# A recommender's embedding gathers from a DRAM copy with the last row repeated, with new orders of work

**Trace summary.** How to read it: one execution, slowest core, us unless ns; L and a number is a source line. 1 busy time by engine, 2 the same in 40 slices (tenths; PEclk the granted TensorE clock), 3 DMA queues, 4 the chain that set the end, 5 groups by cost and what they waited for, 6 DMA issues and landing times. The chain is left out here.

```text
span 941.0 us, 11922 instructions
## 1 busy us (share of the span) xinstructions
PE 796.4 (85%) x3583; PEld 632.2 (67%) x3583; DVE 582.5 (62%) x1735; ACT 512.4 (54%) x974; POOL 470.7 (50%) x451
## 2 busy tenths in 40 slices
PE   4777677989887887979878888888879999999996
PEld 0455555767676765767757676666768788888884
DVE  6465564846665674737474746575578855666668
ACT  2484664746564654646374646474657744444441
POOL 6767366556563656464555555565620024444442
PEclk9888889999997999797998988999999999999999
DMA  9999445353343336142425251424425521111100
GB/s 240 164 167 94 13 43 24 41 45 21 43 22 37 22 41 23 36 23 37 21 40 20 40 41 18 45 20 40 22 36 176 205 67 46 46 45 45 45 0 1
DMA packets 26233, 50.69 MB, mean 54 GB/s; under 512 B 10413, under 2 KB 10669, under 8 KB 26208
## 3 DMA queue, kind: packets, MB, share of 16 engines
q0 software_dynamic: 13344, 13.71, 28.1%
q1 hardware_dynamic: 10128, 27.97, 9.3%
q10 hardware_dynamic: 2736, 8.71, 2.4%
HBM read 41.96 MB, written 8.40 MB: 54 GB/s over the span
## 5 line engine op out<-in xcount | busy, mean ns | idle before, releaser
L495 POOL DMA_INDIRECT xb<-in_L_rec_emb_table,idx x416 | 401.9, 966 | 289.5 <-issue 129.6
L530 PE MATMUL acc<-w_hi,x_hl 128*128 128x512 f32 x416 | 184.5, 443 | 50.9 <-DVE x_hl L1092 40.2
L532 PE MATMUL acc<-w_hi,x_hl 128*128 128x512 f32 x416 | 174.9, 420 | 6.1 <-issue 6.1
L531 PE MATMUL acc<-w_lo,x_hl 128*128 128x512 f32 x416 | 173.8, 418 | 3.6 <-issue 3.5
L530 PEld LDWEIGHTS acc<-w_hi,x_hl 128*128 128x128 f32 x416 | 84.5, 203 | 75.2 <-DVE x_hl L1092 42.2
L514 POOL TENSOR_TENSOR raw_lo<-raw_lo,raw_hi 128x1024 f32<-128x1024 f32 x14 | 33.5, 2392 | 163.3 <-ACT raw_lo L978 156.2
L532 PEld LDWEIGHTS acc<-w_hi,x_hl 128*128 128x128 f32 x416 | 84.6, 203 | 27.6 <-issue 7.8
L530 PE MATMUL acc<-w_hi 128*128 128x512 f32 x256 | 101.2, 395 | 0.0
L532 PE MATMUL acc<-w_hi,w_lo 128*128 128x512 f32 x256 | 100.0, 391 | 0.0
L531 PE MATMUL acc<-w_lo,w_hi 128*128 128x512 f32 x256 | 99.6, 389 | 0.0
L779 ACT CAST g_still<-x_hl 64x384 fp32r<-64x384 f32 (+1 forms) x128 | 97.5, 762 | 2.4
(11 more groups left out here) (119 smaller groups left out, 1361.3 us busy)
## 6 DMA issues: line engine op xcount, KB each, us to landing
raw_lo<-in_L_rec_W SPq DMA_DIRECT2D x26, 512.0 KB, 4.5
h_scratch<-h_row ACTq DMA_DIRECT2D x16, 512.0 KB
raw_hi<-h_scratch SPq DMA_DIRECT2D x16, 512.0 KB, 3.6
xb<-in_L_rec_emb_table,idx POOLq DMA_INDIRECT x416
raw_hi<-in_L_rec_W SPq DMA_DIRECT2D x6, 512.0 KB, 5.3
raw_hi<-in_L_rec_b SPq DMA_DIRECT2D x1, 512.0 KB, 4.2
raw_hi<-in_L_rec_ln_g SPq DMA_DIRECT2D x1, 512.0 KB, 5.2
raw_hi<-in_L_rec_ln_b SPq DMA_DIRECT2D x1, 512.0 KB, 6.0
```

The lines of the kernel that those rows point to most:

```text
L495: nc.gpsimd.indirect_dma_start(out=xb[:, f * DIM:(f + 1) * DIM], out_offset=None, in_=emb, in_offset=bass.IndirectOffsetOnAxis(ap=idx[:, p ...
L530: nc.tensor.matmul(o, a, w, start=first, stop=False)
L531: nc.tensor.matmul(o, a, v, start=False, stop=False)
L532: return nc.tensor.matmul(o, b, w, start=False, stop=last)
```

**Old kernel.**

- median of 3 runs: 942.99 us (942.07 to 943.0)
- the profiled execution: 943.07 us, span 941.0 us
- TensorE busy: 796.4 us (85%)
- VectorE busy: 582.5 us (62%)
- ScalarE busy: 512.4 us (54%)
- GpSimd busy: 470.7 us (50%)
- granted TensorE clock, mean: 0.929
- gathers: 416 indirect DMAs: 28.1% of 16 DMA engines
- weights and other loads, 27.97 MB: 9.3% of 16 DMA engines

**Computes.**

```python
cont_emb = emb_table[:CONT_FIELD][None, :, :] * conts[:, :, None]
cate_emb = emb_table[cates]
cc = jnp.concatenate([cont_emb, cate_emb], axis=1)      # [2048, 39, 64]
gram = jnp.einsum('bfd,bgd->bfg', cc, cc)
pairs = gram[:, ROWS, COLS]                             # 741 pairs of 39 fields
X = jnp.concatenate([cont_emb.reshape(B, -1), cate_emb.reshape(B, -1), pairs], axis=1)
X = relu(layernorm(X @ W1 + b1, ln1_g, ln1_b))          # W1 is 3237 x 1024
X = relu(layernorm(X @ W2 + b2, ln2_g, ln2_b))          # W2 is 1024 x 1024
logit = sigmoid(X @ Wout + bout)
```

**Modification.** Tile 0 gathers from the table with a bound: its indices are clamped to 12,500 rather than 12,499, ScalarE first fills the target with the table's last row, and rows out of bounds are not fetched. In the meantime the table is copied to a DRAM scratch tensor in four parts behind k-tile 6 of W1, and its last row is stored there once for each of 128 partitions. From tile 1 on, the gathers read this copy, and an index beyond the table goes to the partition's own row. v 3 to v 5 are loaded behind k-tiles 9 to 11. The second assignment of STEADY goes, so that the first holds; FIRST and SECOND are new, and so are the orders of ScalarE and VectorE in the first two tiles. The gather of zero-padding rows of W1 becomes a plain load, and some small tiles share memory.

```diff
 V_FIRST = (V_TILES - 1, 0, 1, 2)
-V_BEHIND = {3: 3, 6: 4, 9: 5}
+V_BEHIND = {9: 3, 10: 4, 11: 5}
+TABLE_BEHIND = 6
 V_LAST = 5
 IN_FLIGHT = 4
+COPIES = 4
+COPY_ROWS = VOCAB // COPIES
+COPY_RUN = 25
 
 
 STEADY = (0, "own 1", 1, 2, 3, "factor prev", 4, "own 2", "late prev", 13, 14, "own 3", 15, 16, 17, 18, 5,
           "gram 0", 6, "gram 1", 7, "gram 2", 8, "gram 3", 9, 10, "next 0", 11, 12)
-FIRST = (V_TILES - 1, 0, 1, 2)
-V_BEHIND = {3: 3, 6: 4, 9: 5}
-V_LAST = 5
-IN_FLIGHT = 4
-
-
-STEADY = (0, "own 1", 1, 2, 3, "factor prev", 4, "own 2", "late prev", 13, 14, "own 3", 5, 15, 16, 17, 18, 6, 7,
-          "gram 0", 8, "gram 1", 9, "gram 2", 10, "gram 3", 11, "next 0", 12)
-FIRST = (0, 1, 2, 3, "own 1", 4, 5, 6, "v 4", "own 2", 7, 8, "v 5", "own 3", 9, 10, "gram 0", "gram 1", 11,
+FIRST = (0, 1, 2, 3, "own 1", 4, 5, 6, "own 2", "v 3", 7, 8, "v 4", "own 3", "v 5", 9, 10, "gram 0", "gram 1", 11,
          "gram 2", "gram 3", "next 0", 12)
 SECOND = (0, 1, 2, 3, "factor prev", "own 1", "late prev", 13, 4, 14, 5, 15, 6, "own 2", 16, 17, 18, 7, "own 3", 8, 9,
-          "gram 0", 10, "gram 1", "gram 2", "gram 3", 11, "next 0", 12)
+          "gram 0", "gram 1", 10, "gram 2", "gram 3", 11, "next 0", 12)
 LAST = (0, "own 1", 1, 2, 3, "factor prev", 4, "own 2", "late prev", 13, 14, 15, "own 3", 16, 17, 18, 5,
         "gram 0", 6, "gram 1", 7, "gram 2", 8, "gram 3", 9, 10, 11, "factor", 12)
...
-            (PART_PAD + even, left - even, row + even)]
+            (PART_PAD + even, left - even, row + even), (PART, PART_PAD - PART, PAIR_ROW0)]
...
-    return np.zeros((P, FK), np.int32)
+    return np.arange(VOCAB, VOCAB + P, dtype=np.int32).reshape(P, FK)
 
 
 def build(nc, conts, cates, emb, W1, b1, g1, be1, W2, b2, g2, be2, Wout, bout, rows, out):
+    table = nc.dram_tensor("table_scratch", (VOCAB + P, DIM), F32, kind="Internal").ap()
...
         idx_all = sb("idx_all", [P, TILES * CATE], U32)
-        idx = sb("idx", [P, 2, CATE], U32)
-        rows_sb = sb("rows_sb", [P, FK], U32)
+        idx = idx_all[:, 0:2 * CATE].rearrange("p (x f) -> p x f", x=2)
+        rows_sb = sb("rows_sb", [P, FK], I32)
+        limit = sb("limit", [P, FK])
+        last_row = sb("last_row", [P, DIM])
...
+            sp.dma_start(last_row[:, :], emb[VOCAB - 1:VOCAB, :].to_broadcast([P, DIM])).then_inc(last_row_in, 16)
...
-            loads = [(v_rows(n), n * P, v_rows_in[n]) for n in V_FIRST]
+            def v_load(n):
+
+                return v_rows(n), W1[n * P:n * P + v_rows(n).shape[0], :], v_rows_in[n]
+
+            def table_copy(n):
+
+                part = slice(n * COPY_ROWS, (n + 1) * COPY_ROWS)
+                runs = [t[part, :].rearrange("(a r) d -> a (r d)", r=COPY_RUN) for t in (table, emb)]
+                return runs[0], runs[1], table_in[n]
+
+            loads = [v_load(n) for n in V_FIRST]
             for k in range(EK):
-                loads.append((raw_lo[k][:, :], (CONT + 2 * k) * DIM, w1_in[k]))
+                row = (CONT + 2 * k) * DIM
+                loads.append((raw_lo[k][:, :], W1[row:row + P, :], w1_in[k]))
                 if k in V_BEHIND:
-                    n = V_BEHIND[k]
-                    loads.append((v_rows(n), n * P, v_rows_in[n]))
+                    loads.append(v_load(V_BEHIND[k]))
+                if k == TABLE_BEHIND:
+                    loads += [table_copy(n) for n in range(COPIES)]
             sp.dma_start(raw_lo[EK + FT][PART - 1:PART, :], b1.unsqueeze(0)).then_inc(b1_in, 16)
             for s, row in feature_tiles():
-                loads.append((raw_lo[EK + s][:, :], row, w1_in[EK + s]))
-            for n, (to, row, landed) in enumerate(loads):
+                loads.append((raw_lo[EK + s][:, :], W1[row:row + P, :], w1_in[EK + s]))
+            for n, (to, of, landed) in enumerate(loads):
+                if n == 2 * IN_FLIGHT:
+                    sp.wait_ge(last_row_in, 16)
+                    sp.dma_start(table[VOCAB:VOCAB + P, :], last_row[:, :]).then_inc(last_rows_in, 16)
                 if n >= IN_FLIGHT:
                     sp.wait_ge(loads[n - IN_FLIGHT][2], 16)
-                sp.dma_start(to, W1[row:row + to.shape[0], :]).then_inc(landed, 16)
+                sp.dma_start(to, of).then_inc(landed, 16)
             for at_row, n, row in mixed_tile():
                 sp.dma_start(raw_lo[EK + FT][at_row:at_row + n, :], W1[row:row + n, :]).then_inc(w1_in[EK + FT], 16)
...
-            def rows_under_zeros():
-
-                nc.gpsimd.indirect_dma_start(
-                    out=raw_lo[EK + FT][PART:PART_PAD, :], out_offset=None, in_=W1,
-                    in_offset=bass.IndirectOffsetOnAxis(ap=rows_sb[0:PART_PAD - PART, 0:1], axis=0),
-                ).then_inc(w1_pad, 16)
...
-                    if not first:
+                    if first:
+                        pool.wait_ge(filled, g + 1)
+                    else:
                         pool.wait_ge(trans_ready, NG * (x - 1) + g + 1)
                         stands_alone(pool)
                     for f in range(2 * a, 2 * b):
                         if tied:
                             progress(x, f)
-                        nc.gpsimd.indirect_dma_start(
-                            out=xb[:, f * DIM:(f + 1) * DIM], out_offset=None, in_=emb,
-                            in_offset=bass.IndirectOffsetOnAxis(
-                                ap=idx[:, par, f:f + 1], axis=0),
-                        ).then_inc(gathered[g], 16)
+                        to = xb[:, f * DIM:(f + 1) * DIM]
+                        at_row = bass.IndirectOffsetOnAxis(ap=idx[:, par, f:f + 1], axis=0)
+                        if first:
+                            done = nc.gpsimd.indirect_dma_start(out=to, out_offset=None, in_=emb, in_offset=at_row,
+                                                                bounds_check=VOCAB - 1, oob_is_err=False)
+                        else:
+                            done = nc.gpsimd.indirect_dma_start(out=to, out_offset=None, in_=table, in_offset=at_row)
+                        done.then_inc(gathered[g], 16)
 
             gather(0, 0, first=True)
+            for n in range(COPIES):
+                pool.wait_ge(table_in[n], 16)
+            pool.wait_ge(last_rows_in, 16)
             gather(1, 1)
-            pool.wait_ge(rows_in, 16)
-            rows_under_zeros()
             with pool.Fori(0, (TILES - 2) // 2) as i:
                 for u in range(2):
                     gather(2 * i + (2 + u), u, tied=True)
...
             for n in V_FIRST:
                 v_product(n)
-            v_product(3)
             pe.wait_ge(setup_done, 1)
             transpose_group(0, 0, first=True)
...
-                elif what in ("v 4", "v 5"):
+                elif what in ("v 3", "v 4", "v 5"):
...
-                    act.wait_ge(w1_pad, 16)
...
+            def fill(g):
+
+                a, b = GROUPS[g]
+                to = xb[:, 2 * a * DIM:2 * b * DIM].rearrange("p (f d) -> p f d", d=DIM)
+                nc.scalar.copy(to, last_row[:, :].unsqueeze(1).to_broadcast([P, 2 * (b - a), DIM])).then_inc(filled, 1)
+
+            act.wait_ge(last_row_in, 16)
+            for g in range(NG):
+                fill(g)
             w1_hi_parts(0, 1, 2, 3)
             split_group(0, 0)
-            w1_hi_parts(4, 5, 6)
+            w1_hi_part(4)
+            act.wait_ge(setup_done, 1)
+            gram_copies(0, 0)
+            w1_hi_parts(5, 6)
             split_group(0, 1)
-            act.wait_ge(setup_done, 1)
-            still_copies(0, 0)
+            gram_copies(0, 1)
             w1_hi_part(7)
-            move_copies(0, 0)
-            w1_hi_part(8)
 
...
             def first_tile():
 
                 split_group(0, 2)
-                gram_copies(0, 1)
-                w1_hi_part(9)
+                w1_hi_part(8)
                 gram_copies(0, 2)
-                w1_hi_part(10)
+                w1_hi_parts(9, 10)
                 split_group(0, 3)
                 gram_copies(0, 3)
                 w1_hi_part(11)
@@ -891,7 +913,7 @@
                 w1_hi_part(12)
                 copy_v()
                 split_group(1, 0)
-                w1_hi_parts(13, 14, 15)
+                w1_hi_parts(13, 14, 15, 16, 17, 18)
                 factor_hi(0)
                 split_group(1, 1)
                 late_features_hi(0)
@@ -902,9 +924,7 @@
             def second_tile():
 
                 gram_copies(1, 1)
-                w1_hi_part(16)
                 split_group(1, 2)
-                w1_hi_parts(17, 18)
                 gram_copies(1, 2)
                 split_group(1, 3)
...
-                dve.wait_ge(idx_step, 7)
+                dve.wait_ge(idx_step, 8)
...
                 dve.wait_ge(idx_step, n + 3)
-                TS(to.bitcast(I32), f, 0.0, float(VOCAB - 1), ALU.max, ALU.min).then_inc(count, 1)
-
-            index_chain(0, 0, CATE, idx[:, 0, :], idx_done)
-            index_chain(3, CATE, TILES * CATE, idx_all[:, CATE:TILES * CATE])
-            indices(1, 1)
```

(51 more changed lines are left out.)

**Outcome.** Change in run time: +1.3%.

The kernel took 953.99 us after the change (median; 946.44 to 961.68) against 942.53 us before it: a ratio of 1.0132, with a 95% interval of 1.0088 to 1.0176. It became 1.3% slower. The profiled execution took 953.56 us, with a span of 952.0 us; TensorE was busy for 805.1 us of it, at a mean granted clock of 0.889 (before 0.929).

The account below looks back on a forecast made before the run. It took steady tiles as bound by a TensorE-VectorE loop and the start by DMA engines. From 942.53 us, 18 to 27 us over 13 tiles and 4 us at the start led to 917 us, range 880 to 936.

Parts of the forecast that it names:

- The late start is as it is; the new order gains 1.4 to 2.1 us a tile behind it.: Steady tiles: VectorE's statistics stay late, but the chain behind gram 3 starts some 2 us sooner; 18 to 27 us.
- One chance in four that spreading the repeated row ends the late start, for some 870 us.: Steady tiles: if repeated-row gathers cause VectorE's late start, tiles fall to 36 or 37 us, near 870 us; one in four.
- The DMA engines limit the first 140 us; skipped and spread rows gain 4 us at the end.: First 140 us: skipped rows return 13.5 us, spread rows perhaps 5, copying takes 10; 4 us counted at the end.
- The strongest way to the other side: the takes of gram 0 collide with the normalization, and the copy delays the weights; 948 us.: Early gram 0 loses TensorE 2.90 us again at gram 2 and 3; copy delays weights 10 us; 948 us, slower 0.08.

**Why the prediction was wrong: a row of gathers without a pause holds back the other engines.**

**The main cause.** GpSimd issues 26 gathers a tile, one each 1.25 us, and pauses only where it waits. While such a row runs on without a pause, other engines take their signals late: in nearly every steady tile VectorE began its statistics only 1 to 3 us behind the end of the row. So the delay is the part of the row that is left when the product is done, and 1 to 3 us. The new order of steady tiles brings TensorE past the feature transposes before GpSimd asks for them, so a pause that some tiles had goes, and 14 gathers stand in a row in every tile. VectorE's statistics start 10.5 us behind the product that they need (6.4 us in the tile shown of before), TensorE stops behind it, and the tile takes 43.8 us. One further wait in the gather loop, with every gather, copy and order of the change kept, took the delay down to under 1 us and the kernel from 1.0132 of the time before to 1.002 (0.998 to 1.006). So a kernel with everything that was changed, and without the unbroken row, is as fast as the one before. In the profiled executions the 13 steady tiles (TensorE in tiles 2 to 14) took 569.5 us after the change and 554.6 us with that wait. The kernel before had the same delay in milder form; there they took 565.5 us. These are the delays of all runs, by the row in which the signal fell:

| gathers in the row | delay of the taking engine | start behind the end of the row |
|---|---|---|
| 7 (with the further wait) | 0.0 to 0.8 us | 1.5 to 2.0 us |
| 11 | 5.6 to 6.5 us, 9.5 us once | 2.1 to 2.5 us |
| 12 (the row that the further wait leaves) | 9.4 us | 2.3 us |
| 14, old order | 6.1 to 8.7 us | 2.6 to 2.8 us |
| 14, new order | 8.5 to 10.7 us | 0.5 to 2.7 us |
| 33 | 25 us | 4.4 us |
| 38 | 23.5 us | 2.5 us |
| 11, where a row of 10 stood before it, in seven tiles | 0.1 to 3.5 us | taken inside the row |

It is no law of the length alone: what counts is also how early in the row the signal falls. In the seven tiles of the last line the product was done 6.7 to 8.3 us into the row of 11; where it was done 9 us into it, the statistics waited for its end. (One tile does not fit: tile 1 before the change, with 6.3 us into the row and the 9.5 us of the table.) In the longer rows at the start some signals also came through in the middle, 8 to 12 us late. And in the first 54 us most came through at once, with a row running beside them: in a kernel that held tile 1's gathers back until tile 0 was transposed, ScalarE took tile 0's second group at 40.29 us, 0.03 us behind its transposes. So a row without a pause is where the delays were seen, but not every such row made one.

**"The late start is as it is; the new order gains 1.4 to 2.1 us a tile behind it."** This step failed, and it carried 18 to 27 us of the forecast. The term had the wrong sign: measured between transposes that stand at the same place in both orders, the new order made a steady tile 0.7 us longer in the kernel before (574.1 against 565.5 us for 13 tiles), and 0.8 us longer with the rest of the change (569.5 against 558.9). The late start of the statistics was taken as fixed to the product before it, when it was fixed to GpSimd's row. With only the order changed the kernel became slower, 949.95 us or 1.0094 (1.0051 to 1.0138) of before; with the order put back in the kernel after, the ratio was 1.0065 (1.0023 to 1.0108) instead of 1.0132. One k-tile earlier in the order bought nothing: the statistics waited for GpSimd either way. By the ratios the order costs 0.7 (1.0132 less 1.0065) to 0.9% of the 1.3%, the surest part of the loss.

**"One chance in four that spreading the repeated row ends the late start, for some 870 us."** The suspicion that gathers make the late start was right, and the reason was wrong. The statistics that TensorE completes in the last tile, without gathers beside them, have no late start; but it is GpSimd's issue that matters, not the traffic. With the repeated row put back the gathers took 30.0% of the DMA engines instead of 5.8%, and the time was 950.17 us or 1.0101 (1.0063 to 1.0139), not above that of the change. In the Trainium skill, page "Perfetto Trace Analysis", section "DMA Instruction — SWDGE (GPSIMD)", the profiler's end of such an instruction is where its descriptors are written and not where the data has moved. The trace agrees, with 966 and 971 ns an issue whether a packet takes 317 or 66 ns. And where the delay was gone the tile took 42.7 us, not the 36 or 37 that this branch counted on: single tiles of 35.8 to 37.1 us occur, but in most cases the next takes some 48 us.

**"The DMA engines limit the first 140 us; skipped and spread rows gain 4 us at the end."** The transfers did get cheaper: from 20 to 80 us the DMA engines were busy for 54% instead of 98%. These are the windows of the kernels after and before, in this order (stretch, length, TensorE's busy us, granted clock, DMA share, GB/s):

```profile
20.00:80.00 60.00, 33.52 (x97) 0.73 0.54 189
```

```profile
20.00:80.00 60.00, 43.71 (x161) 0.83 0.98 162
```

But TensorE did less in that stretch, 33.52 instead of 43.71 us. Rows skipped in tile 0 brought nothing forward: in the first 40 us its gathers moved 0.20 MB instead of 0.62, at 2.1% of the DMA engines instead of 34.9%, but its first group was transposed at 28.35 us against 27.34 before, and the fourth at 65.59 against 55.21. With gathers that no longer wait for a transfer, GpSimd runs through 46 in a row. TensorE, ScalarE and GpSimd of the kernel after, from their timelines:

```profile
48.32 0.49 PE L570 MATMUL tr<-ident,xb 128*128 128x128 f32 x3
...
65.59 0.55 PE L570 MATMUL gr<-ident,xb 128*128 128x128 f32 x3
```

```profile
56.87 0.48 ACT L787 CAST x_hl<-tr 128x384 fp32r<-128x384 f32 x1 [10.59 <-remote]
...
75.19 0.48 ACT L787 CAST x_hl<-gr 128x384 fp32r<-128x384 f32 x1 [11.57 <-remote]
```

```profile
71.31 0.95 POOL L513 DMA_INDIRECT xb<-table_scratch,idx_all  x1 [0.30 <-issue]
75.94 0.94 POOL L513 DMA_INDIRECT xb<-table_scratch,idx_all  x1 [3.69 <-remote]
```

Tile 0's third and fourth group were transposed by 48.32 + 0.49 = 48.8 and 66.1 us and taken at 56.87 and 75.19 us; the row's last gather starts at 71.31. Tile 0's statistics came at 122.1 us instead of 115.3. The prediction weighed the start by DMA traffic alone and put it down as a gain of 4 us; in the profiled executions tile 2 was reached 7.6 us later (148.4 against 140.8), and 5 to 13 us later in all four kernels with the changed start against the two with the old one. In how far the start adds to the end is less sure: after the order was put back, 0.65% (0.23 to 1.08) were left, and waits between the groups of tile 1's gathers, which brought tile 0's statistics forward by 14 us, gave a total of 953.52 us, 1.0154 (1.006 to 1.0248), in which no gain can be seen.

**"The strongest way to the other side: the takes of gram 0 collide with the normalization, and the copy delays the weights; 948 us."** The side was right and given too small a chance, but neither reason was. The copy's four parts landed in 7.2 us each (median), and the last load of W1 was issued by about 46 us and had landed by 60, where before the issues ran to about 72 us and the transfers past 80: the copy did not delay the weights. The takes do wait in a bunch behind the statistics, but only because these start late; with the delay gone and the same order, TensorE stood 0.21 us before gram 3.

**The reading that was missed.** The trace before showed VectorE idle for 8.70 us on a "remote" signal while its product had been complete for 6.4 us. A wait whose shown cause is long done was taken as a constant, and the sum was built on it. Its length varied from tile to tile with GpSimd's rows: some 6.4 us behind rows of 11, and 6.1 to 7.8 behind rows of 14. In the two short tiles of before it was missing or small. In tile 2 (37.1 us) the product was done in a pause, and VectorE, busy until then, took it without idle time; in tile 3 (39.9 us) it was done early in a row of 11 and taken 1.8 us later:

```profile
240.89 1.29 DVE L1190 BATCH_NORM_STATS2 small<-acc 128x6 f32<-128x512 f32 x2 [1.28 <-remote]
```

That was there to be read. In the Trainium skill, "Perfetto Trace Analysis", section "Tensor Engine Instruction (MATMUL, LD_WEIGHTS)", the end of a matmul in the profile is an estimate. The delays are against such ends; where nothing is held the taking engine starts as little as 0.03 us behind them (626.28 against 626.25 us in the kernel with the further wait), so this doesn't explain 6 or 10 us.

**What stays open.** The further wait was not tried in the kernel before. That kernel has rows of 11 and 14 too and might gain by it, so a part of what the wait gives back could make up for another loss, the start above all. Which resource is held between a gather and the other engines' signals isn't known, nor why the rows in the first 54 us mostly held nothing. The profile shows no instruction loads between 300 and 600 us, and it isn't the traffic (30.0 or 5.8% make no difference). That TensorE's matmuls and VectorE's small operations are stretched too, with no wait shown, says that more than the signals is held. With the old order the steady tiles of the changed kernel took 558.9 us and those of the kernel before 565.5; whether the other gathers bring this or it is the difference of two executions isn't known. That the gathers could be spread into short rows all through the tile, which would show what the tile is bound by then, was not tried: the run with one more wait leaves a second row of 12, behind which TensorE stands 8.25 us in each tile. And the share of the start, 0.4 to 0.65% by the ratios (4 to 6 us) and 5 to 13 us up to tile 2 by single profiles, rests on differences of about the width of their intervals. Both attempts to break up the start's rows (holding tile 1's gathers back: 961.11 us, 1.0216; waits between its groups: 953.52 us, 1.0154) failed to shorten the whole, so that the row is the cause there is argued and not shown.

**What to carry to other kernels.**

When an idle time ends on a signal whose sender was long done, look at what GpSimd did meanwhile, before building a sum on it; compare tiles in which the signal falls early and late in its row of indirect DMAs. A change that makes other engines faster can take a pause out of GpSimd's row and so lengthen everything; a wait put into the row where a late signal matters costs little and gave 1.1% here. Cheaper gathers gain nothing where nobody waits for their data.

**What the runs showed of the hardware.**

- In a row of indirect DMA issues without a pause other engines take signals late: by 8.5 to 10.7 us in rows of 14, up to 25 us in a row of 33. Even instructions for which no wait is shown seem stretched: VectorE's 0.16 us operations in the row of 33 were started every 0.71 us (77.19, 77.90, 78.61), where 25 of the same kind took 2.42 us in all at 320.74 in the kernel after, beside a row of 7.
- Gathers whose rows mostly repeat one DRAM row took 317 ns of a DMA engine for each packet, spread rows 66 ns, although both are rows of 256 bytes, 32 packets a gather; the mean time of one issue on GpSimd was 966 and 971 ns.
- Four copies of 781.2 KB each from DRAM to DRAM landed in 7.2 us each (median).
